# Loading wk and wv by input chunk behind four x tiles, with k and v of two groups accumulated together

**Profiler page.** One profiled execution on the slowest core, in us unless ns is written; L12 is line 12 of the kernel. 1 busy time (PEld: TensorE's weight loads), 2 busy tenths in 40 slices (PEclk: granted clock), 3 DMA queues, 4 the chain that ended last, 5 costly groups with the idle time before them and its releaser, 6 DMA issues.

```text
span 1788.9 us, 25246 instructions; the slowest of 8 cores (1785.4 to 1788.9 us)
## 1 busy us (share of the span) xinstructions
PE 1703.0 (95%) x8512; PEld 779.6 (44%) x8512; DVE 969.2 (54%) x1569; ACT 661.0 (37%) x1106; POOL 394.0 (22%) x285
## 2 busy tenths in 40 slices
PE   2999999999998999999999999999999999999997
PEld 0455555555554444444444444444444444444443
DVE  2455566556656455464555545566464555645552
ACT  2455545555553341423414133241432414234140
POOL 2466765766662000000000000000000000000000
PEclk9999999999998999999999999999999999999999
DMA  9579994454541123131221412213131221312113
GB/s 168 163 191 230 217 266 158 159 181 157 177 154 59 36 36 54 29 60 36 36 48 24 71 33 40 47 24 60 36 48 36 36 54 25 64 36 36 24 24 47
DMA packets 54253, 151.12 MB, mean 84 GB/s; under 512 B 4192, under 2 KB 24672, under 8 KB 53488
## 3 DMA queue, kind: packets, MB, share of 16 engines
q0 software_dynamic: 27664, 98.58, 26.0%
q1 hardware_dynamic: 26464, 50.94, 9.4%
HBM read 80.29 MB, written 83.89 MB: 92 GB/s over the span
## 4 chain that ended last, share of the span: by engine, by line
PE 89%; DMA 6%; DVE 2%; issue 1%; POOL 1%; ACT 0%; DVEq 0%; POOLq 0%; ACTq 0%; SPq 0%
PE B L306 38%; PE B L169 20%; PE B L288 13%; PE B L265 12%; DMA x_tm<-x 3%; DMA WT_wv<-wv 3%; PE B L314 2%; PE B L283 2%; PE B L162 1%; PE B L176 1%; DVE qm L462 1%; DMA y<-x_tm 1%; POOL x_tm L587 0%; PE B L189 0%; DVE xk L406 0%
## 5 line engine op out<-in xcount | busy, mean ns | idle before, releaser
L603 POOL DMA_DIRECT2D y<-yt x64 | 54.3, 849 | 1173.4 <-DVE yt L481 1107.8
L564 ACT ACTIVATE th<-B 128x512 f32<-128x512 f32 x128 | 76.5, 597 | 565.3 <-PE B L306 565.2
L306 PE MATMUL B<-M,qm 128*128 128x512 bf16 x1024 | 240.3, 380 | 28.5 <-DVE qm L462 28.5
L169 PE MATMUL B<-WT_wk,XF 128*128 128x512 bf16 x1024 | 235.2, 383 | 11.1 <-DMA WT_wk<-wk 11.0
L306 PE MATMUL B<-WT_wr,xr 128*128 128x512 bf16 x1024 | 244.4, 382 | 0.0
L306 PE MATMUL B<-WT_wvf,k_act 128*128 128x512 bf16 x1024 | 242.2, 379 | 0.0
L169 PE MATMUL B<-WT_wv,XF 128*128 128x512 bf16 x1024 | 235.0, 383 | 7.4 <-DMA WT_wv<-wv 7.4
L288 PE MATMUL B<-xk,WT_wkf 128*128 128x512 bf16 x1024 | 229.7, 382 | 7.7 <-DVE xk L406 7.7
L265 PE MATMUL B<-XF,WT_wq 128*128 128x512 bf16 x1024 | 224.8, 379 | 0.0
L471 DVE SCALAR_TENSOR_TENSOR u<-th,B 128x512 f32<-128x512 f32 x128 | 87.8, 686 | 220.1 <-PE B L306 220.1
L306 PEld LDWEIGHTS B<-M,qm 128*128 128x128 bf16 x1024 | 99.2, 98 | 153.2 <-issue 36.2
(11 more groups left out here) (63 smaller groups left out, 1603.4 us busy)
## 6 DMA issues: line engine op xcount, KB each, us to landing
x_tm<-x SPq DMA_DIRECT2D x64, 512.0 KB, 4.0
y<-x_tm POOLq DMA_DIRECT2D x64, 512.0 KB, 3.9
y<-yt POOLq DMA_DIRECT2D x64, 512.0 KB, 5.6
xnt<-XF POOLq DMA_DIRECT2D x16, 1024.0 KB, 5.8
XF<-xnt SPq DMA_DIRECT2D x16, 1024.0 KB, 5.5
WT_wk<-wk POOLq DMA_DIRECT2D x2, 1024.0 KB, 29.5
WT_wv<-wv POOLq DMA_DIRECT2D x2, 1024.0 KB, 43.9
WT_wo<-wo POOLq DMA_DIRECT2D x1, 2048.0 KB, 17.8
```

The source lines that it names most:

```text
L169: m = e.matmul(PS[bank][:, :], XF[q][:, c, lo:lo + 128], WT[w][:, c, h * 512:(h + 1) * 512], start=(c == 0), stop=(c == NCH - 1))
L306: m = e.matmul(b[:, :], src[:, c, lo:lo + 128], w[:, c, h * 512:(h + 1) * 512], start=(c == 0), stop=(c == NCH - 1))
L564: e.activation(th[j % 2], PS[(NU * ti + AT[("r", j)]) % NR][:, :], AF.Tanh, scale=0.5).then_inc(aTH, 1)
L603: e.dma_start(y_h[gg // NG, (gg % NG) * 128:(gg % NG + 1) * 128, :], yt[gg % 2], accum_op=ALU.add).then_inc(dY[gg % 2], 16)
```

**Timings so far.**

| what | value |
|---|---|
| time, median of 3 runs | 1794.09 us (1792.99 to 1794.68) |
| the profiled execution's own time | 1790.39 us |
| its span, slowest core | 1788.9 us (cores 1785.4 to 1788.9) |
| TensorE matmul busy | 1703.0 us, 95% |
| VectorE busy | 969.2 us, 54% |
| ScalarE busy | 661.0 us, 37% |
| GpSimd busy | 394.0 us, 22% |
| chain that ended last | TensorE 89%, DMA 6%, VectorE 2% |
| granted TensorE clock, mean per core | 0.990 to 0.994 |

**Computes.**

```python
# x: [16, 4096, 1024] f32; all weights [1024, 1024]; 16 heads of 64
xn = _layernorm(x, axis=-1)
# linear attention on xn
q, k, v = split(xn @ wq.T), split(xn @ wk.T), split(xn @ wv.T)
qf = elu(q) + 1.0
kf = elu(k) + 1.0
k_sum = sum(kf, axis=-2)
denom = sum(qf * k_sum[:, :, None, :], axis=-1, keepdims=True) + 1e-6
kv = sum over tokens of kf^T v, per head
attn = ((qf @ kv) / denom) merged @ wo.T + bo
# channel mix on xn, xp = xn shifted by one token
r = sigmoid((mu_r * xn + (1 - mu_r) * xp) @ W_r.T)
kk = relu((mu_k * xn + (1 - mu_k) * xp) @ W_k.T) ** 2
out = x + attn + r * (kk @ W_v.T)
```

**Modification.** Four x tiles are issued ahead of the bias row, and the wait for the identity gets a semaphore of its own. wk and wv are loaded in four pieces each, a piece being two of the eight input chunks at all 1,024 columns. TensorE takes k of groups 0 and 1 chunk by chunk as the pieces land, in banks 0 to 3; then k of groups 2 and 3; then v of groups 0 and 1 chunk by chunk in banks 2 to 5, then v of groups 2 and 3, with kv of the earlier groups behind them. kf_tm grows from two buffers to five. From group 4 on the order of a group is that of before, with kv of group 2 put in at group 4. VectorE's and ScalarE's programs are written out for the first groups to match. `sums` is the pair of BATCH_NORM_STATS2 of a tile (it waits for the tile's load), `aggr` the aggregation, `nmr_of` the scaled mean, `xf` the copy of the transposed tile out of bank 7, `kfeat` and `vcopy` the evictions of k and v; `kexp`, `rstd_of` and `norm` are ScalarE's parts. ScalarE runs one Ln on a constant first.

```diff
+NKF = 5
+FIRST = 4
...
-    kf_tm = [sb("kf_tm%d" % i, [128, C], BF16) for i in range(2)]
+    kf_tm = [sb("kf_tm%d" % i, [128, C], BF16) for i in range(NKF)]
...
+    def bank_k(gg):
+        return {1: 2, 2: 4}.get(gg, 0)
+
+    def bank_v(gg):
+        return {1: 4}.get(gg, 2)
...
         load_x(0)
-        e.dma_start(identsb, ident_h).then_inc(dC, 16)
+        e.dma_start(identsb, ident_h).then_inc(dID, 16)
+        load_x(1)
+        load_x(2)
+        load_x(3)
         e.dma_start(bo_bc, bo_h.to_broadcast([128, C])).then_inc(dC, 16)
-        e.dma_start(bcm_sb, bcm_h).then_inc(dC, 16)
-        load_x(1)
+        load_x(4)
+        e.dma_start(bcm_sb, bcm_h).then_inc(dMU, 16)
         e.dma_start(mur_sb, mur_h).then_inc(dMU, 16)
         e.dma_start(muk_sb, muk_h).then_inc(dMU, 16)
-        for gg in range(2, NGG):
+        for gg in range(5, NGG):
             load_x(gg)
...
+        def proj2(w, bank, c, done):
+
+            for gg in range(2):
+                for h in range(2):
+                    m = e.matmul(PS[bank(gg) + h][:, :], XF[0][:, c, 16 + 128 * gg:144 + 128 * gg],
+                                 WT[w][:, c, h * 512:(h + 1) * 512], start=(c == 0), stop=(c == NCH - 1))
+                    if c == NCH - 1:
+                        m.then_inc(done, 1)
...
-        e.wait_ge(dC, 48)
+        e.wait_ge(dID, 16)
         transposes(0)
-        for gg in range(NGG):
+        transposes(1)
+        e.wait_ge(vXF, 2)
+        for c in range(NCH):
+            if c % 2 == 0:
+                e.wait_ge(dWk[c // 2], 16)
+            proj2("wk", bank_k, c, pK)
+            if c == 2:
+                transposes(2)
+            if c == 4:
+                transposes(3)
+        for gg in (2, 3):
+            if gg == 2:
+                e.wait_ge(vXF, 3)
+            else:
+                transposes(4)
+            for h in range(2):
+                if gg == 3:
+                    e.wait_ge(vKF, h + 1)
+                proj(gg, "wk", bank_k(gg) + h, h, pK)
+        e.wait_ge(vKF, 6)
+        for c in range(NCH):
+            if c % 2 == 0:
+                e.wait_ge(dWv[c // 2], 16)
+            proj2("wv", bank_v, c, pV)
+        for gg in (2, 3):
+            for h in range(2):
+                e.wait_ge(vV, h + 1 if gg == 2 else 4 + h + 1)
+                proj(gg, "wv", bank_v(gg) + h, h, pV)
+            if gg == 2:
+                e.wait_ge(vV, 4)
+            kv(gg - 2)
+        for gg in range(FIRST, NGG):
...
+        sums(0)
+        aggr(0)
+        sums(1)
+        aggr(1)
+        nmr_of(0)
+        sums(2)
+        aggr(2)
+        nmr_of(1)
+        xf(0)
+        sums(3)
+        aggr(3)
+        nmr_of(2)
+        xf(1)
+        nmr_of(3)
+        sums(4)
+        aggr(4)
+        xf(2)
+        xf(3)
+        nmr_of(4)
+        for gg in range(2):
+            for h in range(2):
+                kfeat(gg, h)
+        xf(4)
+        for gg in range(2, 4):
+            for h in range(2):
+                kfeat(gg, h)
+        for n in (5, 6):
+            sums(n)
+            aggr(n)
+            if n == 5:
+                nmr_of(5)
+        for gg in range(4):
+            if gg >= 2:
+                e.wait_ge(pKV, gg - 1)
+            for h in range(2):
+                vcopy(gg, h)
...
+        e.wait_ge(vMS, 1)
+        e.activation(warm, epsln, AF.Ln, bias=epsln)
+        rstd_of(0)
+        rstd_of(1)
+        norm(0)
+        rstd_of(2)
+        norm(1)
+        rstd_of(3)
+        norm(2)
+        norm(3)
+        rstd_of(4)
+        for h in range(2):
+            kexp(0, h)
+        norm(4)
+        for h in range(2):
+            kexp(1, h)
+        for gg in (2, 3):
+            for h in range(2):
+                kexp(gg, h)
+        rstd_of(5)
+        norm(5)
+        rstd_of(6)
...
-        e.dma_start(WT["wk"][:, :, 0:512], w_h["wk"][:, :, 0:512]).then_inc(dW["wk"], 16)
-        e.dma_start(WT["wk"][:, :, 512:1024], w_h["wk"][:, :, 512:1024]).then_inc(dWk1, 16)
-        e.dma_start(WT["wv"][:, :, 0:512], w_h["wv"][:, :, 0:512]).then_inc(dW["wv"], 16)
-        e.dma_start(WT["wv"][:, :, 512:1024], w_h["wv"][:, :, 512:1024]).then_inc(dWv1, 16)
-        e.wait_ge(dC, 48)
+        for n, done in (("wk", dWk), ("wv", dWv)):
+            for i in range(4):
+                e.dma_start(WT[n][:, 2 * i:2 * i + 2, :], w_h[n][:, 2 * i:2 * i + 2, :]).then_inc(done[i], 16)
+        e.wait_ge(dC, 16)
```

More of the change, by code:

```diff
@@ L67, in build @@
     ones = sb("ones", [128, 1], F32)
+    warm = sb("warm", [128, 1], F32)
     st6 = [sb("st6_%d" % i, [128, 12], F32) for i in range(4)]
@@ L101, in sem @@
         return nc.alloc_semaphore(name=n)
-    dC, dMU, dXF = sem("dC"), sem("dMU"), [sem("dXF%d" % i) for i in range(2)]
-    dW = {n: sem("dW_" + n) for n in WNAMES}
-    dWk1, dWv1 = sem("dWk1"), sem("dWv1")
+    dID, dC, dMU, dXF = sem("dID"), sem("dC"), sem("dMU"), [sem("dXF%d" % i) for i in range(2)]
+    dW = {n: sem("dW_" + n) for n in ("wq", "wo", "wr", "wkf", "wvf")}
+    dWk, dWv = [sem("dWk%d" % i) for i in range(4)], [sem("dWv%d" % i) for i in range(4)]
     dX = [sem("dX%d" % i) for i in range(NX)]
@@ L171, in proj @@
             m.then_inc(done, 1)
+        def proj2(w, bank, c, done):
[5 more added lines that the diff above has]
+                        m.then_inc(done, 1)
         def kv(gg):
-            g, p = gg % NG, gg % 2
+            g, p, pk = gg % NG, gg % 2, gg % NKF
             for pr in range(NCH):
                 m = e.matmul(PS[4 + pr // 4][:, (pr % 4) * 128:(pr % 4 + 1) * 128],
-                             v_tm[p][:, pr * 128:(pr + 1) * 128], kf_tm[p][:, pr * 128:(pr + 1) * 128],
+                             v_tm[p][:, pr * 128:(pr + 1) * 128], kf_tm[pk][:, pr * 128:(pr + 1) * 128],
                              start=(g == 0 and pr % 4 == 0), stop=(g == NG - 1 and pr % 4 == 3))
@@ L199, in pe_prog @@
             for h in range(2):
[L200 to L204, removed]
+                e.wait_ge(vKF, 2 * (gg - 1) + h + 1)
+                proj(gg, "wk", bank_k(gg) + h, h, pK)
             if NG + 2 <= gg < NG + 10:
@@ L212, in pe_prog @@
                 fold(m, 6)
+            if gg == FIRST:
+                kv(2)
             for h in range(2):
[L214 to L222, removed]
+                e.wait_ge(vV, 2 * (gg - 1) + h + 1)
+                proj(gg, "wv", bank_v(gg) + h, h, pV)
+            if gg == NG + 1:
+                e.wait_ge(vEXT, 1)
+            kv(gg - 1)
             if gg == NG + 1:
@@ L319, in dve_prog @@
     def dve_prog(e):
-        e.memset(epsln, 1e-5)
+        e.memset(epsln, 1e-5).then_inc(vMS, 1)
         e.memset(ones, 1.0)
@@ L323, in dve_prog @@
         for s in range(S):
-            m = e.memset(km[s], 0.0)
-        m.then_inc(vMS, 1)
+            e.memset(km[s], 0.0)
         def extract(s):
@@ L340, in ksums @@
             e.tensor_copy(km[s][64:128, 1:128:18], PS[b][64:128, 0:8]).then_inc(vKM, 1)
[L342 to L377, removed]
@@ new lines, in nmr_of, with sums, aggr @@
+        def nmr_of(n):
+            e.wait_ge(aRS, n + 1)
+            e.tensor_scalar(nmr[n % 4], mv[n % 4][:, 0:1], rstd[n % 4], -1.0, ALU.mult, ALU.mult
+                            ).then_inc(vNMR, 1)
+        def sums(n):
+            e.wait_ge(dX[n % NX], 16 * (n // NX + 1))
+            for h in range(2):
+                e.bn_stats(st6[n % 4][:, 6 * h:6 * h + 6], x_tm[n % NX][:, h * 512:(h + 1) * 512]
+                           ).then_inc(vBS, 1)
+        def aggr(n):
+            e.wait_ge(vBS, 2 * (n + 1))
+            e.bn_aggr(mv[n % 4], st6[n % 4]).then_inc(vBN, 1)
@@ new lines, in xf, with kfeat @@
+        def xf(n):
+            ti, lo = n // 4, 16 + 128 * (n % 4)
+            e.wait_ge(pT, n + 1)
+            if n % 4 == 0 and ti >= 2:
+                e.wait_ge(pV, 8 * (ti - 1))
+                e.wait_ge(dXN[ti % 2], 16 * (ti // 2))
+            e.tensor_copy(XF[ti % 2][:, :, lo:lo + 128], PTb[:, 0:1024]).then_inc(vXF, 1)
+        def kfeat(gg, h):
+            e.wait_ge(aKE, 2 * gg + h + 1)
+            e.scalar_tensor_tensor(kf_tm[gg % NKF][:, h * 512:(h + 1) * 512], PS[bank_k(gg) + h][:, :], 0.0,
+                                   eT[h], ALU.max, ALU.add).then_inc(vKF, 1)
@@ new lines, in vcopy @@
+        def vcopy(gg, h):
+            e.wait_ge(pV, 2 * gg + h + 1)
+            e.tensor_copy(v_tm[gg % 2][:, h * 512:(h + 1) * 512], PS[bank_v(gg) + h][:, :]).then_inc(vV, 1)
+        sums(0)
[17 more added lines that the diff above has]
+        nmr_of(4)
@@ new lines, in dve_prog @@
+        for gg in range(2):
[15 more added lines that the diff above has]
+                vcopy(gg, h)
+        for gg in range(FIRST, NGG):
+            if gg + 2 < NGG:
+                nmr_of(gg + 2)
+            if gg + 3 < NGG:
+                sums(gg + 3)
+            if gg + 1 < NGG:
+                xf(gg + 1)
+            if gg + 3 < NGG:
+                aggr(gg + 3)
+            if gg >= NKF:
+                e.wait_ge(pKV, gg - NKF + 1)
```

(51 more changed lines are left out.)

**Estimate beforehand.** TensorE's wait for weights in the first 60 us was taken as the bound: loss falls from 47.7 to 32.5 us, gaining 15, about 6 given back, leaving 9; forecast 1784 us, 1775 to 1791.

**Effect.** The kernel now needs 0.68% less time.

| | the kernel before | the changed kernel |
|---|---|---|
| time, undisturbed executions | 1792.88 to 1794.68 us | 1781.53 and 1781.79 us |
| ratio, 95% interval | 1 | 0.9932 [0.9913, 0.9952] |
| the profiled execution's own time | 1790.39 us | 1781.79 us |
| first-stage tile 6, start of its transposes, median of the cores | 84.75 us | 72.14 us |
| second stage, first matmul, median of the cores | 551.97 us | 539.84 us |

The change makes the kernel 12 us faster (0.0068 x 1793.5). Two of the changed kernel's four timed executions, 1916.2 and 2004.37 us, had one die at a lower clock; they stand in its raw median of 1848.99 us and are left out of the ratio. The difference is all there when TensorE turns to tile 6 (tiles are counted from 0): 84.75 - 72.14 = 12.6 us, and 12.1 us at the start of the second stage.

A forecast was written before the change was run, and what follows sets the result against it.

The forecast's parts named there:

- the last wv landing near 50 us: Weight loads at the start: the same bytes still have to come, so the last wv load lands near 50 us.
- its 15 us: First 60 us: TensorE work moved ahead of the last wv landing cuts its loss from 47.7 to 32.5 us, gaining 15.
- The sum: TensorE's loss around the last wv landing: 50 + 13.3 - 30.8 = 32.5 us.
- The 6 us given back to tile 5: VectorE sums tiles 5 and 6 before evicting v; tile 5's load waits for y's first store: about 6 us lost.
- the 4 of the sum: Tile 5's x load, ahead of VectorE's sums and v evictions: some 4 us for the load.
- v of group 2 start 10 us behind a landing at 50: TensorE after the last wv landing: v of group 2 starts about 10 us later instead of 3.5.
- TensorE's lost time: First 60 us: 47.7 us lost before, 32.5 after the change, with about 6 us lost again to tile 5.
- the gain would last to the end: After the first groups: everything later keeps its order, so the gain, 9 up to 15 us, stays.
- The slower case: Four x tiles and the pieces push the last landing to about 62 us, VectorE still awaiting tile 5: near 1798; slower 0.06.

The follow-up runs named there:

- the half rows: The changed kernel with each piece of wk and wv loaded by two DMAs of 512 columns: 0.9962 of the time of the kernel before.

**Why the prediction was right, and where its reasons were not.**

The prediction named 1784 us, 1775 to 1791, and the kernel takes 1781.5 us. The direction and the size hold. The main cause is not the one it named.

**The main cause is that the weights land 9 us sooner.** The prediction left the last wv landing near 50 us, "the same bytes still have to come". It came at 41.1 us (before: 50.3), because wk and wv are read in pieces of two input chunks at all columns instead of two column halves. With that alone, and every engine in its old order, the last landing came at 41.0 us and the kernel took 0.9949 [0.9928, 0.9969] of the time, 9.1 of the 12.2 us. The other way round, with the old column halves in the otherwise changed kernel, the last landing went back to 51.0 us and the kernel took 0.9988 [0.9977, 0.9999], a gain of 2.2 us. This is the step that failed: bytes were taken for time, and the form of the loads was not priced.

**TensorE's new order, from which the prediction drew its 15 us, does not pay by itself.** The step said that before the last wv landing TensorE finishes k of four groups and most of v of two. Three runs speak against it. With the old halves it gave the 2.2 us above (that run also makes TensorE wait for all of wk before its first k, so it takes away more than the early landing). With the pieces, but x loaded in the old order between the small tensors, it gave 0.9992 [0.9980, 1.0004], nothing that is measured. And in the changed kernel itself v begins only at 47.1 us, 6 us behind that core's last wv landing, not before it. The sum left out what comes ahead of v. From the first k matmul to the first v it takes 19 to 22 us (25.3 to 47.1 in the change, 37.0 to 56.0 with the old x order, 37.7 to 56.5 with the halves), since k of groups 0 and 1 ends on all four banks together and ScalarE and VectorE then need their turns: the chain goes through them from 37.1 to 46.9 us. And the first k matmul waits for x.

**The x tiles are a bound that the prediction did not have.** It priced no wait for the first five of them. TensorE's waits in the first 70 us of the changed kernel (what for: us in total, times, longest) are these:

```profile
PE B L175 <- ACT xn_tm L609: 21.0, 2, 16.9
PE B L190 <- DVE XF L410: 2.3, 1, 2.3
PE B L190 <- DVE kf_tm L414: 2.1, 1, 2.1
PE B L175 <- DVE XF L410: 1.6, 1, 1.6
PE B L182 <- DVE v_tm L419: 1.3, 2, 1.0
```

21.0 us are for normalised tiles, none for weights. VectorE's sums wait 21.3 us for x loads in the same stretch; the last of these waits, 6.8 us for tile 4, stands ahead of tile 2's copy in VectorE's program and is where the chain of waits runs. That the four x tiles go first is what makes the new order work: put back behind the bias row and the small tensors, tile 2's sums start at 29.5 instead of 17.1 us and tile 6 at 81.4 instead of 72.1. But the x tiles first do nothing for the old order: with all of the change's loads and the old order the kernel took 0.9961 [0.9947, 0.9974], tile 6 at 77.0 us, against 74.8 with the pieces alone. So order and x tiles pay only together: 74.8 - 72.1 = 2.7 us at tile 6 on top of the pieces (71.0 to 73.5 us over the cores, against 72.6 to 76.2; the intervals of the two ratios overlap, so the size of this last part is less sure than the rest).

**The 6 us given back to tile 5 were not given back.** The prediction took 6 us off because VectorE evicts v only behind tile 5's sums, and tile 5's load waits for y's first store, which lands behind the weights. The mechanism is real and its condition did not come. In the changed kernel y's first store is issued at 30.36 us and the load that waits for it goes out at 42.51, 1.4 us behind the last wv piece, as the prediction had read it from 52.61 us in the kernel before. But that is early enough: VectorE comes to tile 5's sums at 49.33 and finds it there. With each piece split into two loads of 512 columns, where the weights landed at 43.4 us in the median and VectorE came to these sums earlier, it waited 9.08 us for tile 5 and TensorE 9.12 us behind it (on the slowest core, where the load went out at 45.71 us and the sums began at 53.96, so it took up to 8.3 us and not the 4 of the sum); that kernel took 0.9962 [0.9948, 0.9975].

**So the number came out of errors that cancel.** The prediction had v of group 2 start 10 us behind a landing at 50, at 60 us. It started at 56.2: the landing was 9 us earlier and the way from it to v of group 2 was 15 us, not 10. TensorE's lost time, counted as the prediction counted it, is the time at which it turns to tile 5's transposes less the work done till then: 65.3 - 30.8 = 34.5 us, against 47.7 before and 38.5 predicted. That the gain would last to the end held: 12.6 us at tile 6, 12.1 at the second stage. The slower case, a landing at 62 us, adds up to 1797 us by the same terms, not 1798.

**What to carry to other kernels.**

Before moving work around a late load, ask why the load is late: the same bytes in other pieces came 9 us sooner and were most of this gain. An order that does more work in front of a wait pays only as far as its inputs are there, so the loads that feed it have to be put in order with it, and each of the two may be worth nothing or less without the other. Where several changes come together, try them crosswise; here the new order without one of its two partners, the pieces or the x tiles first, gave 0.999 of the time, and would have been thrown away.

**What the runs showed of the hardware.**

**The form of a casting load.** With each weight in two column halves of all eight chunks the last wv landed by 50 to 51 us in two kernels, in four or eight pieces by chunk by 41 to 43 us in six, with the same bytes. In the changed kernel with the old halves the profiled core's view of WT_wv ends

```profile
L699 POOL DMA_DIRECT2D WT_wv<-wv x2: 873/873/873, 3.6 to 4.4; - x2
...
DMA to landing us min/median/max: 42.5/44.7/46.9
```

so its last landing is 4.4 + 46.9 = 51.3 us. In the windows at the end of the loads (the last three columns are the granted clock, the mean busy share of the 16 DMA engines, which can pass 1 since it adds up the packets' times, and GB/s) it shows

```profile
44.00:46.00 2.00, 2.00 (x15) 1.04 (x13) 0.81 (x2) 0.00 (x0) 0.00 (x0) 1.00 0.99 243
46.00:48.00 2.00, 2.00 (x11) 0.88 (x9) 0.21 (x1) 1.54 (x3) 0.00 (x0) 1.00 0.69 146
48.00:50.00 2.00, 2.00 (x11) 0.88 (x9) 1.18 (x2) 1.91 (x4) 0.17 (x1) 1.00 0.55 149
```

and the kernel with each piece split into two loads of 512 columns, which land at 44.1 us on its profiled core,

```profile
40.00:42.00 2.00, 0.53 (x3) 0.04 (x1) 1.43 (x3) 1.85 (x4) 1.98 (x2) 1.00 1.11 209
42.00:44.00 2.00, 1.40 (x7) 0.71 (x8) 1.04 (x2) 1.71 (x4) 2.00 (x2) 1.00 1.08 381
```

With the halves the mean share falls to 0.55 while a weight is still outstanding; with the pieces it is 1.08 in the last two microseconds before the landing. Whether some of the engines had run dry, and whether it is the shape of the halves or their number that does it, stays open.

**Longer rows of the weights make x later.** With the pieces and the old x order the sums of tile 2 started at 29.5 and 29.7 us, against 19.3 with the halves. That the weights go faster is not what does it. With the x tiles first, in one order of the engines and with a last landing between 41 and 43.4 us, these sums started at 12.3, 14.3 and 17.1 us where a row of the weights was 1, 2 and 4 KB; and the halves, also of 1 KB, landed 7.6 us later than the half rows and had the sums at 15.4 us. Weights and x come through different queues on the same 16 engines. The Trainium skill, "DMA: Bandwidth & Descriptors", section "Queues, rings and completion order", says that an engine takes turns between its queues packet by packet. A queue with longer packets would then take more of each turn, and the trace agrees in direction: the weights' queue has 27,664 packets on the page of before and 24,656 after, for the same 98.58 MB. In the packet records of the traces a packet of these weights took 98, 173 and 322 ns in the median where a row was 1, 2 and 4 KB, and one of x 172 ns in all three. That the turns are the cause is not shown by a run of its own.

**The clock fell on some cores behind a short wait.** On the profiled core of the changed kernel TensorE waited 2.07 us for kf_tm ahead of 47.14 us:

```profile
45.00:50.00 5.00, 2.93 (x9) 1.08 (x9) 3.29 (x6) 3.17 (x6) 4.49 (x3) 0.77 0.73 252
```

The granted clock of 45 to 50 us was 0.77 there and of 50 to 55 us 0.89, so part of it went at 1.2 GHz, and v of groups 0 and 1 took 8.75 us for 32 matmuls, where 32 take 6.91 at 2.4 GHz. In the kernel with each piece split into two loads of 512 columns the profiled core waited the same 2.07 us, and the same 32 matmuls took 7.07 us; on five of its other cores they took 8.72 to 8.75 us behind the same wait. Of the changed kernel's eight cores three (1, 2 and 5) show such a fall between 45 and 55 us, the other five 1.00 throughout. So the same wait came with either level, and nothing here says which cores keep the full one. The column does not show every slow stretch: on the same core it reads 1.00 from 25 to 30 us, where the first 12 matmuls of k took 5.28 us, 0.44 us each, against 0.22 at 2.4 GHz.
